# Relational count strips of a graph layer made two at a time: four PSUM banks, one signal and one 1600-column copy

## The diff under test

A step now counts two strips, that is four matmuls into PSUM banks 0 to 3, with one signal to ScalarE, which copies the 1600 columns of the four banks in one instruction. Before, strips alternated between banks 0-1 and 2-3, and TensorE waited for the copy of two strips ago; now step k waits for the copy of step k-1. The ring of one-hot tiles has four places and not three; VectorE makes the two strips of step k+1 after step k-1 is counted. The step without products at the start of each pair (`gap`) is gone, and the costs by which steps are dealt out to slots are new.

```diff
+HSTEPS = HSTRIPS // 2
-GATHERS, ONEHOTS, HOTS, RINGS = 6, 4, 3, 4
+GATHERS, ONEHOTS, HOTS, RINGS = 6, 4, 4, 4
...
-        n, gap = TILES * PARTS, 1
-        begin.append(max(HSTRIPS * MADE, begin[-1] + 2 * HSTRIPS))
+        n = TILES * PARTS
+        begin.append(max(HSTEPS * MADE, begin[-1] + 2 * HSTEPS))
...
-            own = begin[w + 1] - begin[w] - gap
+            own = begin[w + 1] - begin[w]
             for i in range(own):
-                self.pieces[begin[w] + gap + i].append((w, n * i // own, n * (i + 1) // own))
-        cost = [max(5, 2 + sum(b - a for _, a, b in p)) for p in self.pieces]
+                self.pieces[begin[w] + i].append((w, n * i // own, n * (i + 1) // own))
+        cost = [max(9, 3 + sum(b - a for _, a, b in p)) for p in self.pieces]
...
                 def turn_counts(k):
...
-                    to = halves[...][:, :, q * RSTRIP * R:(q + 1) * RSTRIP * R]
-                    nc.scalar.activation(to.rearrange("p t (b m) -> p t b m", b=2),
-                                         ps[:, 2 * (k % 2):2 * (k % 2) + 2, 0:RCELLS].rearrange("p b (m t) -> p t b m", t=TILES), ACT.Copy)\
+                    to = halves[...][:, :, 2 * q * RSTRIP * R:2 * (q + 1) * RSTRIP * R]
+                    nc.scalar.activation(to.rearrange("p t (b m) -> p t b m", b=4),
+                                         ps[:, 0:4, 0:RCELLS].rearrange("p b (m t) -> p t b m", t=TILES), ACT.Copy)\
                         .then_inc(rstrip_copied, 1)
...
-                def count_rstrip(k):
-                    if k >= 2:
-                        pe.wait_ge(rstrip_copied, k - 1)
-                    pe.wait_ge(rhots_ready, k + 1)
-                    for c in range(2):
-                        last = nc.tensor.matmul(ps[:, 2 * (k % 2) + c, 0:RCELLS], rlow_hot[:, k % HOTS, c, :], rcell_hot[:, k % HOTS, c, :],
-                                                start=True, stop=True)
+                def count_rstrips(k):
+                    if k:
+                        pe.wait_ge(rstrip_copied, k)
+                    pe.wait_ge(rhots_ready, 2 * k + 2)
+                    for strip in (2 * k, 2 * k + 1):
+                        for c in range(2):
+                            last = nc.tensor.matmul(ps[:, strip % 2 * 2 + c, 0:RCELLS], rlow_hot[:, strip % HOTS, c, :],
+                                                    rcell_hot[:, strip % HOTS, c, :], start=True, stop=True)
                     last.then_inc(rstrip_counted, 1)
...
                 def strip_hots(k):
...
-                        dve.wait_ge(rstrip_counted, k - HOTS + 1)
+                        dve.wait_ge(rstrip_counted, (k - HOTS) // 2 + 1)
...
-                    for k in range(HOTS - 1):
+                    for k in range(2):
                         strip_hots(k)
...
-                            if k + HOTS - 1 < MADE * HSTRIPS:
-                                strip_hots(k + HOTS - 1)
+                            for strip in (2 * k + 2, 2 * k + 3):
+                                if strip < MADE * HSTRIPS:
+                                    strip_hots(strip)
```

More of the change, by code:

```diff
@@ L140, in __init__ @@
         for w in range(pairs):
-            begin.append(HSTRIPS * len(self.number))
+            begin.append(HSTEPS * len(self.number))
             own, held = 2 * ((w + 1) % 2), w - 1 if w else None
@@ L151, in __init__ @@
                 for place in places:
-                    self.tenant.append(held if place not in self.buffer[begin[w] // HSTRIPS:] else None)
+                    self.tenant.append(held if place not in self.buffer[begin[w] // HSTEPS:] else None)
                     self.buffer.append(place)
@@ L534, in halves_done @@
         def halves_done(s):
-            return [j for j in range(MADE) if HSTRIPS * j + HSTRIPS - 1 in made.steps[s]]
+            return [j for j in range(MADE) if HSTEPS * j + HSTEPS - 1 in made.steps[s]]
         def row_step(s):
@@ L657, in relational @@
                             continue
-                        sp.wait_ge(rstrip_copied, HSTRIPS * (j + 1))
+                        sp.wait_ge(rstrip_copied, HSTEPS * (j + 1))
                         sp.dma_start(rcounts_dram[made.number[j], :, :], halves[made.buffer[j]]).then_inc(halves_stored[made.buffer[j]], 16)
@@ L783, in rest_of @@
                                     steps = made.steps[n - AHEAD]
-                                    pool.wait_ge(rstrip_counted, min(steps[0] + len(steps) * j // chunks + 1, MADE * HSTRIPS))
+                                    pool.wait_ge(rstrip_counted, min(steps[0] + len(steps) * j // chunks + 1, MADE * HSTEPS))
                                     pool.nop(nofuse=True)
@@ L954, in turn_counts @@
                 def turn_counts(k):
-                    j, q = k // HSTRIPS, k % HSTRIPS
+                    j, q = k // HSTEPS, k % HSTEPS
                     if q == 0 and made.stores(j):
@@ L960, in turn_counts @@
                     act.wait_ge(rstrip_counted, k + 1)
-                    to = halves[made.buffer[j]].rearrange("p (t m) -> p t m", t=TILES)[:, :, q * RSTRIP * R:(q + 1) * RSTRIP * R]
-                    nc.scalar.activation(to.rearrange("p t (b m) -> p t b m", b=2),
-                                         ps[:, 2 * (k % 2):2 * (k % 2) + 2, 0:RCELLS].rearrange("p b (m t) -> p t b m", t=TILES), ACT.Copy)\
+                    to = halves[made.buffer[j]].rearrange("p (t m) -> p t m", t=TILES)[:, :, 2 * q * RSTRIP * R:2 * (q + 1) * RSTRIP * R]
+                    nc.scalar.activation(to.rearrange("p t (b m) -> p t b m", b=4),
+                                         ps[:, 0:4, 0:RCELLS].rearrange("p b (m t) -> p t b m", t=TILES), ACT.Copy)\
                         .then_inc(rstrip_copied, 1)
@@ L1015, in relational @@
                         for k in made.steps[s]:
-                            if k < MADE * HSTRIPS:
+                            if k < MADE * HSTEPS:
                                 turn_counts(k)
@@ L1345, in sum_product @@
                             pe.wait_ge(low_ready, 3 * XG)
-                            pe.wait_ge(rstrip_copied, HSTRIPS * made.made[u])
+                            pe.wait_ge(rstrip_copied, HSTEPS * made.made[u])
                             if u:
@@ L1352, in sum_product @@
                             if u == 0:
-                                pe.wait_ge(rstrip_copied, MADE * HSTRIPS)
+                                pe.wait_ge(rstrip_copied, MADE * HSTEPS)
                             if u == 1:
@@ L1440, in relational @@
                         for k, step in zip(made.steps[s], in_step):
-                            if k < MADE * HSTRIPS:
-                                count_rstrip(k)
+                            if k < MADE * HSTEPS:
+                                count_rstrips(k)
                             sum_and_add(2, s, products_, at, at + len(step))
```

## The program it belongs to

```python
def _rgcn_layer(x, W, SW, b, src, dst, rel):
    xt = jnp.einsum('nd,rde->rne', x, W)
    msg = xt[rel, src]
    agg = jax.ops.segment_sum(msg, dst, num_segments=x.shape[0])
    return jax.nn.relu(agg + x @ SW + b)

x = _layernorm(x + gcn(x, ...), axis=-1)
y = _rgcn_layer(_rgcn_layer(x, w1, sl1, b1, ...), w2, sl2, b2, ...)
x = _layernorm(x + y, axis=-1)
```

## The kernel as it stood

| | before |
|---|---|
| time, median of 3 runs | 1631.88 us |
| the profiled execution's own time / its span | 1633.79 / 1631.9 us |
| PE (TensorE matmuls) busy | 1492.7 us, 91% |
| DVE (VectorE) busy | 783.6 us, 48% |
| ACT (ScalarE) busy | 525.4 us, 32% |
| POOL (GpSimd) busy | 912.5 us, 56% |
| mean granted TensorE clock | 0.983 |
| first and last matmul of a strip start at | 446.1 and 1084.2 us |

### Profiler output for the unedited kernel

The page is one execution under the profiler, slowest core; times in us unless marked ns, Lnnn a source line. Parts: engine busy times, 40 slices in busy tenths (PEclk is TensorE's granted clock), DMA queues, the critical chain, the costliest instruction groups (busy, mean ns, idle before and its releaser), DMA issues.

```text
span 1631.9 us, 25391 instructions
## 1 busy us (share of the span) xinstructions
PE 1492.7 (91%) x9744; PEld 924.2 (57%) x9744; DVE 783.6 (48%) x2390; ACT 525.4 (32%) x749; POOL 912.5 (56%) x931
## 2 busy tenths in 40 slices
PE   1479989999879999999999999998999999999996
PEld 1364554444436666656665666664566666656665
DVE  8989992134656666657666666631010011001101
ACT  1465541011345555546555554530000000000000
POOL 6700000000077777767766777636777777777775
PEclk9999999999979999999999999999999999999997
DMA  4311340452545555556546554424566665655651
GB/s 134 123 82 82 132 179 34 161 202 103 199 159 181 187 186 173 210 198 218 176 157 223 187 178 167 170 67 148 213 218 215 214 223 214 216 199 185 221 178 48
DMA packets 67474, 275.85 MB, mean 169 GB/s; under 512 B 19989, under 2 KB 25855, under 8 KB 54677
## 3 DMA queue, kind: packets, MB, share of 16 engines
q1 hardware_dynamic: 37940, 213.87, 33.9%
q0 software_dynamic: 29408, 60.29, 13.3%
HBM read 153.70 MB, written 120.38 MB: 168 GB/s over the span
## 4 chain that ended last, share of the span: by engine, by line
PE 70%; DVE 15%; POOL 5%; issue 5%; DMA 4%; ACT 1%; POOLq 0%; DVEq 0%; ACTq 0%
PE ps L1365 36%; DVE hot_mem L1651 9%; PE ps L1388 8%; PE ps L1249 8%; PE ps L1337 7%; PE ps L1429 3%; POOL acc L789 3%; PE ps L1279 3%; DMA acc<-table_rel,edges 2%; PE ps L1415 2%; POOL node_id L789 2%; DMA node_id<-table_rel,edges 2%; DVE xn L1899 1%; ACT blocks L962 1%; POOL acc L732 1%
## 5 line engine op out<-in xcount | busy, mean ns | idle before, releaser
L789 POOL DMA_INDIRECT node_id<-table_rel,edges x445 | 434.4, 976 | 506.4 <-DMA table_rel<-node_id 352.8
L789 POOL DMA_INDIRECT acc<-table_rel,edges x429 | 418.4, 975 | 164.7 <-issue 111.6
L1365 PE MATMUL ps<-blocks,raw 128*128 128x512 f16 x1500 | 439.3, 381 | 9.0 <-DVE xn L1899 8.4
L962 ACT ACTIVATE blocks<-ps 128x800 f16<-128x800 f32 x384 | 318.3, 836 | 229.8 <-PE ps L1337 226.3
L1365 PE MATMUL ps<-blocks,dinv 128*128 128x512 f16 x1200 | 381.9, 381 | 0.0
L1887 DVE TENSOR_SCALAR hot_mem<-cell_h,rel_cols 128x128 f16<-128x128 f16 x768 | 167.1, 272 | 152.3 <-PE ps L1337 149.8
L1388 PEld LDWEIGHTS ps<-raw,node_id 128*128 128x128 f32 x996 | 187.6, 195 | 81.6 <-issue 21.4
L1365 PE MATMUL ps<-blocks,edges 128*128 128x512 f16 x600 | 228.9, 381 | 0.0
L1890 DVE TENSOR_SCALAR hot_mem<-cell_h,rel_cols 128x400 f16<-128x400 f16 x768 | 227.1, 337 | 0.0
L1388 PEld LDWEIGHTS ps<-raw,acc 128*128 128x128 f32 x962 | 178.7, 191 | 72.0 <-issue 14.9
L1365 PEld LDWEIGHTS ps<-blocks,raw 128*128 128x128 bf16 x1500 | 159.1, 113 | 96.2 <-issue 16.3
(11 more groups left out here) (183 smaller groups left out, 1277.8 us busy)
## 6 DMA issues: line engine op xcount, KB each, us to landing
rcounts<-blocks SPq DMA_DIRECT2D x44, 1600.0 KB
blocks<-rcounts SPq DMA_DIRECT2D x44, 1600.0 KB, 9.9
counts<-blocks SPq DMA_DIRECT2D x6, 3200.0 KB, 10.9
blocks<-counts SPq DMA_DIRECT2D x5, 3200.0 KB, 10.7
table_rel<-node_id SPq DMA_DIRECT2D x50, 256.0 KB, 2.1
table_rel<-xn SPq DMA_DIRECT2D x50, 256.0 KB, 2.3
node_id<-table_rel,edges POOLq DMA_INDIRECT x445
acc<-table_rel,edges POOLq DMA_INDIRECT x429
```

The lines of the kernel that those rows point to most:

```text
L789: nc.gpsimd.indirect_dma_start(got[m % GATHERS][:, j, :], None, tables_rel[layer - 2], bass.IndirectOffsetOnAxis(ap=row_i[:, first + j:fir ...
L962: nc.scalar.activation(to.rearrange("p t (b m) -> p t b m", b=2), ps[:, 2 * (k % 2):2 * (k % 2) + 2, 0:RCELLS].rearrange("p b (m t) -> p t ...
L1365: last = nc.tensor.matmul(ps[:, bank, 0:2 * HCOLS], part, half_pairs[u % 2][:, :, t * HCOLS:(t + 1) * HCOLS], start=(k == 0), stop=(k == T ...
```

## Timing with the edit

Slower: a run takes 0.84% more time than it did.

The changed kernel takes 1647.11 us (median of 10 runs, 1644.88 to 1649.26) where the kernel before takes 1633.19 us in the runs beside it: the ratio is 1.0084, 95% interval 1.0073 to 1.0096. By the medians that is 13.9 us slower.

A forecast was written before the change was run, and what follows sets the result against it. TensorE's own stream was taken as the bound. Waits of 7 us, less a little, in the six three-half pairs and 5 us at the start, mostly swallowed, gave 1632 plus 5, about 1637 us, range 1624 to 1654.

The forecast's parts named there:

- within 0.5%: Whole kernel: the case that the time stays within 0.5% of the kernel before, given a chance of 0.48.
- slower by over 0.5%: Whole kernel: the case that the change is slower by more than 0.5%, given a chance of 0.38.
- TensorE's own stream sets the pace: Where strips are made: matmuls follow without a hole, 0.21 us a product and 0.17 a strip matmul, so almost nothing to remove.
- ScalarE's gain lies off the path: ScalarE's copies: two of 836 ns become one of 1.5 to 1.67 us; it idled 157 us ahead of 230 us of copies.
- steps with 9.4 products: Pairs with two halves: 0.67 + 2.0 us and about 0.5 us of messages, some 3.2 us, hide the copy.
- A loop of some 2.45 us against 2.4 us of work: Six pairs with three halves: 6.25 products a step, about 2.4 us with messages, leave nothing spare against the copy's loop.
- 0.1 us in 72 steps, 7 us: Six pairs with three halves: waits put at 0.1 us in 72 steps, 7 us, less a little for steps that hide it.
- VectorE's one-hots can be late at slot starts too: Slot starts: one-hots made a step ahead in one burst behind VectorE's row copies can be late; no size of its own.
- Eight steps in series at the start, 5 us: Layer start: eight steps without products, some 0.7 us longer each, 5 us, mostly swallowed by TensorE's 7.29 us wait for gathers.
- the other side: Pairs' starts: evener steps without the empty one remove some 0.4 us waits at 20 pairs: 1622 us; faster by over 0.5%: 0.14.
- The prediction's sum: Whole kernel: 1632 us plus 5, about 1637 us.

## Review

### Why the prediction was right or wrong

The forecast was 1637 us, with 1624 to 1654 as range and "within 0.5%" as the likeliest case. Measured were 1647.11 us against 1633.19, 0.84% slower: inside the range, on the forecast's side, but the move is 13.9 us and not 5, and "slower by over 0.5%" had been given 0.38.

The main cause of the outcome: with one copy for four banks TensorE can count two strips only after ScalarE has emptied all four, so count, copy and next count form a loop of 2.44 us. In the six pairs of halves that have three new halves made beside them, the plain step has only 2.31 us of TensorE's own work. Together with one-hots that come late there, these six pairs take 216.9 us where they took 202.7; the 13 pairs with two new halves together take 384.4 us before and after. With the copy split in two again the six pairs took 210.8 us, with the one-hots made two steps ahead 213.0, and with both 205.4.

Point by point:

- That TensorE's own stream sets the pace, that the change has almost nothing to remove there, and that ScalarE's gain lies off the path: right. ScalarE is busy 29 us less (525.4 to 496.1) and nothing of it is seen in the time. The copy of 1600 columns was put at 1.5 to 1.67 us and took 1.502 us. The Trainium skill, "ScalarE: Activation LUTs", section "What ACT_TABLE_LOAD costs", has 0.833 ns a column and 186 ns for an instruction with immediate scale and bias. The trace nearly agrees: from 836 ns for 800 columns and 1502 ns for 1600 it is 0.833 ns a column and 170 ns an instruction.
- That steps with 9.4 products, in the pairs with two halves, hide the copy: right. The shortest of these steps takes 2.81 us, longer than the loop, and none shows a wait for the copy. That the 13 pairs take 384.4 us before and after is in part chance: the one ahead of the last three-half pair gave some 2.3 us to that pair (it took 30.2 us and takes 27.9), and the others lost about as much; TensorE waits 7.6 us for VectorE's copy of the sums in the 13 and had waited 4.6.
- A loop of some 2.45 us against 2.4 us of work in the six other pairs: the mechanism was right and the loop's length too (2.44 us). The work was put too high: it is 2.31 us with six products and two messages, so plain steps have a hole of 0.13 us, and steps with one message or behind a longer step have 0.2 to 0.38 us. On the other hand only 29 of the 72 steps are that short; the rest hold a seventh product, more messages or other matmuls.
- 0.1 us in 72 steps, 7 us, for the loop and the one-hots together: this is the mis-sized term. The six pairs lost 14.2 us, 0.20 us a step. The copy loop alone gives 6.1 us of it (by splitting the copy) to 7.6 us (what splitting it brings when the one-hots are early already, 213.0 to 205.4), and its 29 holes add up to 5.7 us. That 7 us would have held for the loop alone is luck in its working: 0.20 us in 29 steps, not 0.1 us in 72.
- That VectorE's one-hots can be late at slot starts too: named, but given no price of its own. It is 3.9 to 5.4 us by the same two comparisons (216.9 to 213.0, 210.8 to 205.4). At the start of a slot VectorE first has other work, in the first of the six pairs the copy of the sums, the messages' one-hots and a part of a tile's split (557.03 to 558.69 us), and only then writes the strips' one-hots; TensorE now needs two strips of them at once where it needed one. TensorE's waits for one-hots in all pairs were 0.7 us before and 4.9 us after, and none were left with the one-hots made two steps ahead.
- Eight steps in series at the start, 5 us, mostly swallowed by the wait for gathers: right in kind, too small in size. Most of these steps took 3.11 us each, at a granted clock of 0.50, and the first products started at 472.65 us where they had started at 463.69, 9 us later. But the 7.29 us wait for gathers that had followed vanished. Products ran at the lower clock for a while in both kernels, until about 477 us in the change and 478 before. From the first strip's matmul to the copy of the first sums the loss is 1.0 us.
- On the other side, that evener steps remove some of the 0.4 us waits at the pairs' starts: no. TensorE waited 8.4 us for the sums before and 9.6 after.
- The gap, the step without products at each pair's start. The prediction's sum gave leaving it out nothing, only its other side did. It is no free part: put back into the change it costs 18.9 us more, 1665.98 us, because a step without products shows the whole loop; left out of the kernel before it costs 0.49%, 1642.22 us, because the second strip's count had covered VectorE's copy of the sums.

With the copy split and the one-hots early the six pairs are still 2.7 us above the kernel before, but 2.3 us of that is the part that moved: the last two-half pair and the last three-half pair behind it take 68.4 us together in the kernel before and 68.5 us in this one. What stays open is why the other pairs with two halves lost some 2.3 us; their longer waits for the sums fit it, and no run isolated the new costs by which steps are dealt out. Nor was the change tried with a copy that starts on its first two banks while the other two are counted and still gives one signal.

On PSUM the Trainium skill, "PSUM — Partial Sum Buffer", section "Summary: rules for kernel authors", says that an engine should read another bank than the one matmuls write, with semaphores kept by bank. The runs agree in what that is worth here: when the copies took turns on banks 0-1 and 2-3 the holes ahead of the counts were gone (six pairs, 216.9 to 210.8 us), and with all four banks under one signal there is no other bank to write.

### What to carry to other kernels

Before two small handovers are merged into one, write down the round trip: last matmul, copy of the larger tile, signal back, against the work that the shortest step (not the mean one) has to hide it. Here the mean step was long enough, and 29 of the 72 steps in the six tightest pairs were 0.13 to 0.38 us too short; the producer on the other side (the one-hots) lost part of its lead by the same merging, which added 4 to 5 us to the 6 to 8 us of the loop. And a saving on an engine that idles 40% of the time ahead of its work pays nothing, while the buffer that it gives up in exchange was what kept the busy engine running.

### What the runs showed of the hardware

- Holes of up to about 0.16 us between matmuls do not appear as idle time, since the modelled end of a matmul lies later than the start of the next (0.59 us shown for two products that start 0.43 us from their successor). In the change the page's list gives 0.4 us of waiting for copies in the pairs, while splitting the copy brought 6.1 us. Distances between starts are to be compared instead.
- Time won ahead of a slower stream is given back. With half the copy left out the start of the layer was 5.2 us shorter and the next pair 3.5 us longer; with the copy split and the one-hots made two steps ahead TensorE waited 6.78 us for gathers in the start of the layer and 3.88 us in the pair behind it.
- GpSimd's gather instructions can take longer while VectorE writes one-hots without a pause. With the copy split and the one-hots made two steps ahead, VectorE was busy all the time from 450 to 462 us, and the gathers took 1.28 us each (0.94 us where VectorE was idle):

```profile
455.90 1.28 POOL L791 DMA_INDIRECT node_id<-table_rel,edges  x1 [0.30 <-issue]
...
474.95 0.95 POOL L791 DMA_INDIRECT node_id<-table_rel,edges  x1 [0.31 <-issue]
```

  The 16th gather, for which TensorE waited until 475.03 us, was so issued later. The Trainium skill, "GPSIMD Engine Reference", section "Specifications", lists the SBUF interfaces as shared with VectorE, with contention against VectorE instructions in a 2-port mode or with two SBUF inputs. The trace would fit that, but whether the one-hots' instructions are of these kinds no run shows. Nor is a busy VectorE the whole of it: in the kernel before it was shown busy from 450 to 462 us as well, and the gathers there took 0.94 to 1.28 us.
- A wait of TensorE can have a cost behind it. Before, TensorE idled 7.29 us ahead of 472 us, and in the 6 us that followed the granted clock was 0.50 (the level of 1.2 GHz), two products taking 0.85 us from start to start and not 0.43.
